# The additive mask of a windowed attention, written by eight bf16 matmuls in 64x32 parts of the TensorE array in place of two full-width ones

### Which function is being tuned?

```python
def local_attention(q, k, v):                       # w = WINDOW = 32
    bq = q.reshape(b, h, nw, w, d)
    bk2, bv2 = look(bk), look(bv)                   # own window and the one before it: 64 keys
    ...
    mask = (it < jb) | (it > jb + w) | (jb == -1)   # causal, within the window, no key before the sequence
    sim = jnp.einsum('bhwie,bhwje->bhwij', bq, bk2) * QK_SCALE
    sim = jnp.where(mask, -jnp.finfo(sim.dtype).max, sim)
    attn = jax.nn.softmax(sim, -1)
    out = jnp.einsum('bhwij,bhwje->bhwie', attn, bv2)
```

### Which lines change?

Each of the two 512-column halves r of the slot is masked by four matmuls instead of one. Matmul (j, r) contracts the 64 partitions of half r with a 64x32 block of the bf16 identity and writes the 32 PSUM partitions of window j: the parts of the array that the score matmuls use as well. Since the block is taken at the start of the half, all windows copy the mask's rows 0 to 31 of that half, and the table of the sequence's first tile is chosen for window 0 alone; the host constant is changed accordingly.

```diff
                     elif kind == "S":
                         first_tile = int(n % QT == 0)
-                        for r in range(2):
-                            nc.tensor.matmul(ps[:, r * GT:(r + 1) * GT], c.identb[:],
-                                             c.mask[:, first_tile, None, :].broadcast_to([P, NC, 2 * WIN]),
-                                             start=True, stop=False, skip_group_check=True)
+                        for j in range(WPT):
+                            rows = first_tile if j == 0 else 0
+                            for r in range(2):
+                                half = slice(64 * r, 64 * r + 64)
+                                nc.tensor.matmul(ps[32 * j:32 * j + 32, r * GT:(r + 1) * GT], c.identb[half, 64 * r:64 * r + WIN],
+                                                 c.mask[half, rows, None, :].broadcast_to([64, NC, 2 * WIN]),
+                                                 start=True, stop=False, skip_group_check=True)
                         pe.wait_ge(*read("qT", n))
                         pe.wait_ge(*read("kT", n))
...
-    start = np.where((np.arange(P)[:, None] < WIN) & (j < 0), f(NEG), ordinary)
+    start = np.where(j < 0, f(NEG), ordinary)
```

### Where does the old version spend its time?

One profiled execution on the slowest core, in us unless ns is written; L12 is line 12 of the kernel. 1 busy time (PEld: TensorE's weight loads), 2 busy tenths in 40 slices (PEclk: granted clock), 3 DMA queues, 4 the chain that ended last, 5 costly groups with the idle time before them and its releaser, 6 DMA issues. The chain is left out here.

```text
span 1916.8 us, 66310 instructions
## 1 busy us (share of the span) xinstructions
PE 1732.7 (90%) x29548; PEld 1053.4 (55%) x29548; DVE 1481.3 (77%) x1486; ACT 1031.4 (54%) x1357; POOL 1161.3 (61%) x578
## 2 busy tenths in 40 slices
PE   5776699999999999998999999999998999999996
PEld 3443365555555555555556555555555655555552
DVE  3995598888788787887888878878788788787742
ACT  2222465565565565556556546556555655655653
POOL 4784687565567565566656657656665665655631
PEclk8987699999999999999999999999999999999998
DMA  4000021121222112221113212112211111221110
GB/s 142 1 0 1 17 69 52 36 60 43 79 69 53 45 52 75 57 63 51 41 46 89 60 49 61 43 49 86 63 48 50 52 47 40 63 62 46 51 42 22
DMA packets 75888, 99.48 MB, mean 52 GB/s; under 512 B 22486, under 2 KB 35540, under 8 KB 75476
## 3 DMA queue, kind: packets, MB, share of 16 engines
q1 hardware_dynamic: 74916, 94.91, 18.2%
q10 hardware_dynamic: 688, 0.33, 0.1%
HBM read 18.64 MB, written 1.05 MB: 10 GB/s over the span
## 5 line engine op out<-in xcount | busy, mean ns | idle before, releaser
L667 POOL TENSOR_TENSOR rot<-rot 128x1024 f32<-128x1024 f32 x192 | 452.4, 2364 | 384.0 <-DVE rot L822 383.9
L673 POOL TENSOR_TENSOR rot<-rot,rsqrt 128x1024 f32<-128x1024 f32 x192 | 368.0, 1937 | 222.6 <-ACT rsqrt L718 222.6
L934 PE MATMUL ring<-w_qkv,xsA 128*128 128x512 f32 x768 | 371.0, 606 | 6.9 <-PEq L150 4.5
L819 DVE TENSOR_TENSOR rot<-ring,rope_layer 128x1024 f32<-128x1024 f32 x192 | 234.3, 1220 | 95.5 <-ACT squares L709 82.9
L709 ACT ACTIVATE squares<-ring 128x1024 f32<-128x1024 f32 x192 | 195.8, 1020 | 178.1 <-PE ring L934 177.7
L948 PE MATMUL ring<-ident,rot 128*128 128x128 f32 x1536 | 207.5, 278 | 36.8 <-DVE l_prob L842 25.0
L948 PEld LDWEIGHTS ring<-ident,rot 128*128 128x128 f32 x1536 | 173.7, 142 | 110.9 <-issue 62.6
L822 DVE TENSOR_TENSOR rot<-ring,rope_layer 128x1024 f32<-128x1024 f32 x192 | 232.9, 1213 | 0.0
L703 ACT ACTIVATE oT_grp<-ring 128x1024 f32<-128x1024 f32 x96 | 98.4, 1025 | 239.2 <-PE ring L985 175.3
L830 DVE TENSOR_REDUCE ss<-squares 128x16 f32<-128x1024 f32 x192 | 220.3, 1189 | 0.2 <-issue 0.2
L978 PE MATMUL ring<-pT,v_win 64*64 64x32 f32 x9216 | 203.5, 221 | 16.8 <-issue 16.8
(11 more groups left out here) (122 smaller groups left out, 2595.9 us busy)
## 6 DMA issues: line engine op xcount, KB each, us to landing
v_win<-v_tok SPq DMA_DIRECT2D x384, 128.0 KB, 2.4
v_win<-v_tok SPq DMA_DIRECT2D x384, 64.0 KB, 2.1
w_qkv<-in_L_ffn_Wqkv SPq DMA_DIRECT2D x18, 512.0 KB, 5.9
w_o<-in_L_ffn_Wo SPq DMA_DIRECT2D x24, 128.0 KB
w<-in_L_ffn_W SPq DMA_DIRECT2D x6, 341.0 KB
xin<-in_L_attn_x SPq DMA_DIRECT2D x4, 256.0 KB, 4.6
rope<-in_rope SPq DMA_DIRECT2D x1, 1024.0 KB, 7.3
out<-e_rows SPq DMA_DIRECT2D x4, 256.0 KB, 2.3
```

Of the source, the lines that this page charges most:

```text
L667: nc.gpsimd.tensor_tensor(rot[:, x, n % 2, :], rot[:, x, n % 2, :], rot2[:, x, :], ALU.add).then_inc(rot_ready[x], 1)
L673: nc.gpsimd.tensor_tensor(hv, hv, yv[:, x * HEADS:(x + 1) * HEADS, None].broadcast_to([P, HEADS, DH]), ALU.mult).then_inc(unit_ready[x], 1)
L819: nc.vector.tensor_tensor(heads(rot[:, x, n % 2, :]), heads(unit(kind, n)), table(0), ALU.mult).then_inc(t1_ready[x], 1)
L934: m = nc.tensor.matmul(ps[:, h * GT:(h + 1) * GT], c.xsA[:, tile_col(n):tile_col(n) + P], wt.qkv[:, layer % 2, f:f + GT], start=True, stop ...
```

### How long did it take before?

| what | before |
|---|---|
| time, median of 3 runs | 1913.44 us (1903.45 to 1919.16) |
| the profiled execution: its own time, its span | 1918.62 us, 1916.8 us |
| mean granted TensorE clock | 0.968 |
| TensorE matmuls busy | 1732.7 us (90%) |
| TensorE weight loads busy | 1053.4 us (55%) |
| VectorE busy | 1481.3 us (77%) |
| ScalarE busy | 1031.4 us (54%) |
| GpSimd busy | 1161.3 us (61%) |

### Did it help?

Run time went down by 0.66%.

The changed kernel takes 1899.55 us (median of 17 runs, 1893.84 to 1908.82), the kernel before 1912.18 us in the same comparison (median of 17, 1903.45 to 1923.03). The ratio is 0.9934, with a 95% interval of 0.9917 to 0.9952: 12.6 us, or 0.66%, faster. The two profiled executions are 19.2 us apart (spans of 1916.8 and 1897.6 us), because the one of before was itself 6.4 us above its median. The medians and ratios of this document are those of undisturbed runs; a single run, 2042.23 us at a granted clock of 0.833, is left out of them.

The account below looks back on a forecast made before the run. TensorE was taken to bound the kernel where the change acts. Saving 0.21 us on each of 96 tiles gives 20 us; with 15% let go to VectorE waits, 1913.4 - 17 = 1896 us, 8 times in 10 between 1884 and 1915.

Parts of the forecast that it names:

- eight at once: Mask matmuls: if the new eight all run at once they cost what one costs, about 0.27 us, saving 0.26 per tile.
- The local term: Mask in each of 96 tiles: 0.21 us saved per tile, 20 us in all.
- 5.2 at a time: Mask matmuls: at the overlap seen in the score records, a lower bound, they take 0.41 us and save 0.12.
- The way to the slower side: Mask: parts sharing 64 rows run serially, 1.06 us per tile instead of 0.53, about 1964 us; slower by over 1%: 0.15.
- how much of the saving stays on the path: Whole kernel: most of the 20 us stays, 15% goes to waits behind VectorE, leaving 17 us.
- The two waits that the prediction looked at: TensorE idle: 25.7 us of issue in the score matmuls, and 25.0 us of the transposes waiting for VectorE.

### Why was the prediction right, and which term was off?

**The mechanism: eight at once.** The prediction held that the eight small bf16 matmuls run side by side and take about as long as one wide one. They take 0.226 us for all eight, where the wide pair took 0.525 us; one more wide one adds 0.21 us (two more per tile added 0.429 us). The Trainium skill, "TensorEngine Tiling (Array Packing)", section "Key Properties", says that tiles of the array run independently and that a change of the tiling mode drains the engine. The trace fits both: the scores used to start 0.53 us after the mask and now start 0.22 us after it, and 0.09 us of the old distance moved ahead of the mask (0.429 to 0.522 us), where the switch now is.

**The local term: 0.21 us per tile, 20 us in all.** It was chosen between 0.26 us (eight at a time) and 0.12 us (5.2 at a time). Measured as the distance between the units around mask and scores, it is 0.233 us, 22.4 us over 96 tiles: about a tenth more.

**The way to the slower side.** The fear was that parts sharing the same 64 rows would take bf16 columns one after another, four in a row and about 1964 us. Nothing of this is in the trace.

**The term that was mis-sized: how much of the saving stays on the path.** The prediction let 85% of it through, 17 of 20 us, and gave 3 us to waits for VectorE. Measured, 12.6 of 22.4 us arrived, 56% (41 to 71% by the interval of the ratio). With two 64-row matmuls instead of eight small ones, 5.9 of 10.8 us arrived. With the wide pair issued twice, 18.9 of 41.2 us arrived. The two waits that the prediction looked at were not far wrong in the change itself: the "issue" idle time in the scores stayed (25.7 and 25.3 us), and the wait for VectorE grew by 4.6 us (25.0 to 29.6). What it put at nothing is the stretch behind the last tile's scores, 7.7 us longer in the trace. The time, 1899.55 us against a forecast of 1896 us, is closer than its parts, in part by luck: the local saving was 2.4 us larger than predicted and the loss 6.8 us larger.

**Main cause of the measured outcome.** The kernel is faster because TensorE, which sets the pace, spends 0.233 us less per tile on mask and scores, 22.4 us in all. In the two traces this saving arrives in full in the layers: from the first to the last tile's scores 1619.1 us before and 1593.6 us after, 25.5 us less. A loss stands behind the last tile's scores, where 68.5 us became 76.2 us. There TensorE stops for its instructions at three more places (1.39, 0.30 and 1.69 us), and the granted clock is 0.83 instead of 0.88. The places come from the number of instructions. Stops inside the scores fall on one place modulo 256 of TensorE's instructions, and a 16 KB instruction packet had typically landed 1.4 us before it went on. Three kernels issue as many matmuls per tile as before, and take 67.8 to 68.5 us in that stretch. Five issue six more, two more or two fewer, over 96 tiles an odd multiple of 128 instructions each time; all five have the three extra stops, at the same three records, and take 73.8 to 76.3 us.

The traces' books close. Each row below is a kernel against the trace of before, in us. The waits are all idle time of TensorE over 0.15 us, and the time lost at half clock is one minus the granted clock, times the length. These three, with the local saving, are counted from the first to the last tile's scores:

| kernel | mask and scores | waits | lost at half clock | sum | measured there | behind the last scores |
|---|---|---|---|---|---|---|
| the change | -22.4 | -3.4 | 0.0 | -25.8 | -25.5 | +7.7 |
| two 64-row matmuls | -10.8 | +3.2 | -5.1 | -12.7 | -12.8 | -0.7 |
| the pair and six of one column | +1.6 | -7.9 | -1.7 | -8.0 | -9.5 | +6.2 |
| the pair twice | +41.2 | -28.5 | -8.5 | +4.2 | +4.8 | +5.4 |
| no mask | -39.0 | +17.9 | +6.8 | -14.3 | -14.8 | +7.0 |

So how much of a local change arrives is not one share. In the two large steps the waits answer: more work on TensorE shortens them (81.1 to 52.6 us), less work lengthens them (to 99.0 us), and the time lost at half clock falls and rises with them. In the change itself the waits did not grow in sum. Each row is one trace, and the profiled run of before was 6.4 us above its median. So of the 19.2 us between the two traces, 6.6 are not in the medians (12.6 us), and in which stretch a median run differs is not known.

The Trainium skill, "Runtime: NRT & Kernel Launch", section "Instruction fetch mechanics", describes instruction memory as refilled in blocks of 16 KB, 256 instructions, and calls the cost of crossing a block boundary "mostly hidden". The trace agrees with the block; it does not agree with the rest: in the kernel before, the crossings inside the scores alone cost 26 us, up to 2.2 us each.

**What the loss cannot be blamed on alone.** Not on a fixed price of the six added instruction pairs per tile: with six one-column matmuls added to the wide pair, the kernel took 0.9993 of before (0.9975 to 1.001), with shorter waits in the layers and 6.2 us more behind them. Not on VectorE's load alone: with VectorE relieved of a tenth of its busy time, the small masks still gained only 8 to 11 us. And not on the added instructions alone: against that kernel with six one-column matmuls, which has the same number of instructions, the small masks save 24.0 us locally and 11 us in time.

**The clock.** With the mask left out altogether the kernel took 1909.32 us, 0.9987 of before, though TensorE's local time was 39.0 us shorter. There the waits for instructions in the scores grew in length and in number (26.3 us in 20 tiles to 41.0 us in 24), those for VectorE by 7.2 us, and the time at the 1.2 GHz level of TensorE's clock between 230 and 1790 us doubled, from 17.1 to 34.1 us; every such stretch began after a stop or wait of the engine. In the changed kernel the mean granted clock of 17 runs is 0.9661, in 23 runs of the kernel before 0.9699. That is 7 us more lost at half clock (64.5 against 57.5 us), and in the traces 5.2 us of such a difference lie behind the last tile's scores (13.2 against 8.0 us), where the extra stops are. So the 7.7 us there are stops and a lower clock together, and no run here separates the two. How the loss of a median run is divided between that stretch, the waits in the layers and the clock stays open.

### What carries over to other kernels?

A saving on the engine that sets the pace need not arrive in full. Add up, from the traces of both kernels, the local saving, the change of that engine's waits and the time lost to a lower clock, and do it for the steady stretch and for its ends apart; the end is where this change lost 7.7 us. On TensorE, look where "issue" idle time sits in stages of many tiny matmuls: if it falls on every 256th instruction, semaphore instructions counted, it is a wait for instructions. A change of the number of instructions moves these places, and so it can shorten or lengthen stretches that it does not touch. A test that adds instructions must therefore be read by stretches and not by its total time: here 9.5 us less and 6.2 us more looked like nothing. Small bf16 matmuls in disjoint parts of the array were a cheap replacement for a wide one here, where the stage behind them uses the same parts.

### What did the runs show of the hardware that was not expected?

- 64 f32 matmuls in 64x32 parts are 256 TensorE instructions in 1.4 us (128 matmul and 128 weight-load records). A boundary of 256 instructions late in this stage stopped TensorE for up to 2.4 us after the change; 16 KB of instructions took 1.1 us to move on average before it, and TensorE went on typically 1.4 us after they had landed.
- The number of instructions decides where TensorE stops: in five kernels that issue 384 fewer, 384 more or 1152 more than before, the stretch behind the last scores has three stops that three kernels with the number of before do not have, and takes 73.8 to 76.3 us instead of 67.8 to 68.5 us.
- Taking work off TensorE can make the kernel slower: without any mask 1909.32 us, with the eight mask matmuls 1899.55 us. Its waits between the first and the last scores came to 99.0 us against 77.7, and 17.1 us were lost at half clock against 10.2.
- After a stop of 1.92 us the granted clock was 0.50 from 1439.5 to 1442.9 us, and matmuls of 512 f32 columns that take 0.86 us took 1.61 to 1.86 us.
- Each change of the array's division costs about 0.1 us here: a 64-row pair between full-width and 64x32 matmuls added 0.096 us ahead of itself (0.429 to 0.525 us), and the pair was followed 0.32 us later by the scores, where the eight 64x32 matmuls were followed after 0.226 us.
